# Queue order behind the first block group: exponentials, gates, row sums, and split last stores

**Profile.** One profiled execution on the slowest core, in us unless ns is written; L12 is line 12 of the kernel. 1 busy time (PEld: TensorE's weight loads), 2 busy tenths in 40 slices (PEclk: granted clock), 3 DMA queues, 4 the chain that ended last, 5 costly groups with the idle time before them and its releaser, 6 DMA issues.

```text
span 474.0 us, 11635 instructions
## 1 busy us (share of the span) xinstructions
PE 429.8 (91%) x4478; PEld 243.5 (51%) x4480; DVE 289.5 (61%) x795; ACT 369.3 (78%) x503; POOL 169.2 (36%) x166
## 2 busy tenths in 40 slices
PE   6996989999899999999999989999998779889893
PEld 6885233433454645546455434444344567776573
DVE  5799988814335334343252222367768999969946
ACT  2866999996788797887978989999993577778221
POOL 4059200030230320303200016777720677605771
PEclk9798799999999999999999989999999999999988
DMA  6302032179478788797880534222210366732122
GB/s 164 90 2 46 1 46 46 29 160 366 149 209 289 252 279 242 205 309 235 284 235 32 194 113 133 52 73 70 55 47 1 107 172 180 142 54 63 51 73 77
DMA packets 61424, 63.15 MB, mean 133 GB/s; under 512 B 16109, under 2 KB 42250, under 8 KB 61370
## 3 DMA queue, kind: packets, MB, share of 16 engines
q1 hardware_dynamic: 56644, 53.36, 36.7%
q0 software_dynamic: 4320, 8.86, 9.1%
q10 hardware_dynamic: 406, 0.20, 0.1%
HBM read 52.74 MB, written 7.01 MB: 126 GB/s over the span
## 4 chain that ended last, share of the span: by engine, by line
PE 41%; ACT 21%; DVE 19%; issue 10%; DMA 6%; POOL 3%; POOLq 0%; DVEq 0%; ACTq 0%
PE bank L1646 14%; ACT region_b L695 13%; PE scores L1632 6%; DMA region_b<-xn_rows,slot_token 4%; PE scores L1704 4%; PE scores L1692 3%; ACT xn L701 3%; PE bank L1714 2%; POOL region_b L538 2%; ACT L695 2%; PE bank L2009 2%; ACT L701 2%; PE bank L1669 2%; DVE region_a L1332 1%; PE scores L1999 1%
## 5 line engine op out<-in xcount | busy, mean ns | idle before, releaser
L695 ACT ACTIVATE region_b<-scores 128x1024 f32<-128x1024 f32 x256 | 241.2, 1053 | 35.1 <-PE scores L1632 34.2
L1646 PE MATMUL bank<-region_b 128*16 128x256 f32 x2048 | 138.6, 387 | 2.1 <-DVE av_out L990 1.9
L519 POOL DMA_INDIRECT region_a<-xn_rows,slot_token x32 | 32.5, 1014 | 154.7 <-DVE h_rows L1088 103.6
L1632 PE MATMUL scores<-region_b 32*128 32x512 f16 x512 | 71.8, 392 | 10.0 <-ACT region_b L695 6.9
L1646 PEld LDWEIGHTS bank<-region_b 128*16 128x16 f32 x2048 | 46.9, 96 | 58.7 <-issue 32.4
L1632 PEld LDWEIGHTS scores<-region_b 32*128 32x128 f16 x512 | 18.7, 91 | 69.7 <-ACT region_b L695 44.6
L538 POOL DMA_INDIRECT region_b<-xn_rows,slot_token x31 | 35.0, 1128 | 30.1 <-DVE slot_token L1281 21.0
L1088 DVE COPY h_rows<-scores 128x512 f32<-128x512 f32 x32 | 22.1, 692 | 24.7 <-PE scores L1692 24.7
L1104 DVE TENSOR_TENSOR slots_io<-bank,region_a 128x512 f32<-128x512 f32 x8 | 5.5, 692 | 51.1 <-PE bank L1714 51.1
L1692 PE MATMUL scores<-region_a,slots_io 128*64 128x512 f32 x128 | 32.8, 610 | 0.2
L1714 PE MATMUL bank<-region_a,xn 128*64 128x128 f32 x512 | 32.4, 280 | 0.4 <-issue 0.4
(11 more groups left out here) (315 smaller groups left out, 680.1 us busy)
## 6 DMA issues: line engine op xcount, KB each, us to landing
region_a<-in_L_ffn_w SPq DMA_DIRECT2D x64, 512.0 KB, 6.0
region_b<-in_L_ffn_W SPq DMA_DIRECT2D x31, 128.0 KB, 2.3
region_a<-in_L_ffn_b SPq DMA_DIRECT2D x17, 128.0 KB, 2.7
slot_out<-slots_io SPq DMA_DIRECT2D x8, 256.0 KB, 8.2
y_out<-region_b SPq DMA_DIRECT2D x7, 256.0 KB, 2.7
region_a<-in_L_attn_x SPq DMA_DIRECT2D x4, 256.0 KB, 4.4
xn_rows<-xn SPq DMA_DIRECT2D x1, 1024.0 KB, 5.1
region_a<-in_L_ffn_W SPq DMA_DIRECT2D x1, 1024.0 KB, 6.0
```

The source lines that it names most:

```text
L519: g.indirect_dma_start(ring_in[m % RING], None, xn_rows, bass.IndirectOffsetOnAxis(IDX[:, m:m + 1], 0), bounds_check=T - 1, oob_is_err=Tru ...
L695: a.activation(PR[:, n % PBUF, 2 * h:2 * h + 2, :], S[:, 2 * pair:2 * pair + 2, :], ACT.Exp, scale=SCALE).then_inc(s["exp_done"], 1)
L1632: last = mm(S[:, 2 * PAIR_OF[half] + j % 2], KT[head, hg, keys], QT[head, hg, BLK * c:BLK * c + BLK], start=True, stop=True)
L1646: last = mm(AV[32 * j:32 * j + VW, cols], VA[:, tile, HG * (g % NHG) + j, :], PR[:, st % PBUF, j, cols], start=(st == 0 and half == 0), st ...
```

**Starting point.**

| | before |
|---|---|
| median of 3 runs | 476.34 us (475.45 to 477.72) |
| the profiled execution | 475.74 us |
| its span in the trace | 474.0 us |
| TensorE busy | 429.8 us (91%) |
| ScalarE busy | 369.3 us (78%) |
| VectorE busy | 289.5 us (61%) |
| GpSimd busy | 169.2 us (36%) |

**Reference program.**

```python
x = L0_attn_x                                    # (2, 1024, 128)
xn = _layernorm(x)
x = x + _L0_attn_ref(xn, ...) + _L0_ffn_ref(xn, ...)
xn = _layernorm(x)
# _L1_attn_ref: rvk = xn @ W_rvk.T; k, v through a recurrence along the sequence;
#               out = (sigmoid(r) * wkv) @ W_out.T
# _L1_ffn_ref:  probs = softmax(xn @ Wg); the top two of 8 experts;
#               sum over both of p * (relu(xn @ W1[e] + b1[e]) @ W2[e] + b2[e])
x = x + _L1_attn_ref(xn, ...) + _L1_ffn_ref(xn, ...)
```

**Change tried.** TensorE, ScalarE, VectorE and SyncE get some of the same pieces in another order, the last block group gets another PSUM bank (4 for 7), and the store of the third chunk is split in two halves of two tiles. The expert numbers that `block_down` needs are read in the middle of `block_up`, no longer ahead of the transposes. On TensorE the gates of chunk 1 move from place 10 to place 14; on ScalarE the exponentials of chunk 2 move to earlier places and the gates of chunk 1 from 11 to 14.

```diff
 SyncE:
-            for c in (0, 1, 3, 2):
-                ...
-                sp.dma_start(out_v[:, CH * c:CH * c + CH, :], BASE[:, CH * c:CH * c + CH, :]).then_inc(out_done[c % 2], 16)
+            for c in range(2):
+                sp.wait_ge(s["rows_done"], CH // 2 * (c + 1))
+                sp.wait_ge(s["fin_sb"], c + 1)
+                store_out(CH * c, CH * c + CH, out_done[0])
+            sp.wait_ge(s["rows_done"], 5)
+            sp.wait_ge(s["fin_sb"], 3)
+            store_out(2 * CH, 2 * CH + 2, out_done[0])
+            sp.wait_ge(s["acc_done"], E1)
+            sp.wait_ge(s["fin_sb"], NC)
+            store_out(CH * SPARSE, NT, out_done[1])
+            sp.wait_ge(s["rows_done"], 6)
+            store_out(2 * CH + 2, 3 * CH, out_done[1])
 ScalarE:
             def block_rows(g):
+                bank = 4 if g == GROUPS - 1 else 7
...
+                if u == 4:
+                    state_exps(2)
                 if u == 7:
                     after_norm(NC - 1)
-                    state_exps(2)
+                    output_exps(2)
                 if u == 9:
                     keys(3)
-                    output_exps(2)
-                if u == 11:
-                    gates_cols(1)
+                if u == 10:
                     gate_exps(2)
                 if u == 14:
+                    gates_cols(1)
                     state_exps(3)
 VectorE:
             time_mix(3)
+            time_mix_out(2)
             top_gates(2)
             masked_gates(2)
             dve.wait_ge(s["g_ready"], 3)
             gate_parts(slice(ST_TILES, NT), CH)
-            time_mix_out(2)
             time_mix_end(2)
             mixed(1)
             time_mix_states(3)
+            accumulate(0)
             time_mix_out(3)
-            accumulate(0)
+            accumulate(1)
+            mixed(2)
             time_mix_end(3)
-            mixed(2)
-            accumulate(1)
             accumulate(2)
             rows_combined(0)
             accumulate(3)
             rows_combined(1)
+            rows_combined(2)
             accumulate(4)
             mixed(3)
+            rows_combined(3)
             accumulate(5)
-            rows_combined(2)
+            rows_combined(4)
             accumulate(6)
-            rows_combined(3)
             accumulate(7)
-            rows_combined(4)
             rows_combined(5)
 TensorE:
             def turn_blocks(g):
-                experts[g] = [pe.value_load(...) for b in group_blocks(g)]
             def block_up(g):
                 for k in range(HC1):
+                    if k:
+                        experts[g] = [pe.value_load(...) for b in group_blocks(g)]
             def block_down(g):
+                bank = 4 if g == GROUPS - 1 else 7
+                if g == GROUPS - 1:
+                    pe.wait_ge(s["xg_sb"], GROUPS)
-                if g:
+                elif g:
                     pe.wait_ge(s["sy_sb"], g)
             def down2(e):
-                    pe.wait_ge(s["sy_sb" if e else "xg_sb"], GROUPS)
+                    pe.wait_ge(s["sy_sb"], GROUPS)
             def slot(u):
-                if u == 10:
+                if u == 14:
                     gates_out(1)
-                if u == 14:
                     finish(1)
```

More of the change, by code:

```diff
@@ L449, in _, with store_out @@
                     load_blocks(g + WRING)
-            for c in (0, 1, 3, 2):
[L451 to L454, removed]
-                sp.wait_ge(s["fin_sb"], c + 1)
-                sp.dma_start(out_v[:, CH * c:CH * c + CH, :], BASE[:, CH * c:CH * c + CH, :]).then_inc(out_done[c % 2], 16)
-            for a in range(2):
-                sp.wait_ge(out_done[a], 16 * NC // 2)
+            def store_out(first, last_tile, done):
+                sp.dma_start(out_v[:, first:last_tile, :], BASE[:, first:last_tile, :]).then_inc(done, 16)
+            for c in range(2):
+                sp.wait_ge(s["rows_done"], CH // 2 * (c + 1))
+                sp.wait_ge(s["fin_sb"], c + 1)
+                store_out(CH * c, CH * c + CH, out_done[0])
[7 more added lines that the diff above has]
+            store_out(2 * CH + 2, 3 * CH, out_done[1])
+            sp.wait_ge(out_done[0], 16 * 3)
+            sp.wait_ge(out_done[1], 16 * 2)
         @block.gpsimd
@@ L779, in block_rows @@
                 n = len(group_blocks(g))
-                a.activation(YB[:, g % 2, 0:n, :].rearrange("p i d -> p (i d)"), ps[7][:, 0:P * n], ACT.Copy).then_inc(s["sy_sb"], 1)
+                a.activation(YB[:, g % 2, 0:n, :].rearrange("p i d -> p (i d)"), ps[bank][:, 0:P * n], ACT.Copy).then_inc(s["sy_sb"], 1)
             def relus(e):
@@ L1956, in turn_blocks @@
                     pe.wait_ge(s["mw_in"], 32)
-                experts[g] = [pe.value_load(EBU[0:1, b:b + 1], min_val=0, max_val=E1 - 1) for b in group_blocks(g)]
                 for i, b in enumerate(group_blocks(g)):
@@ L1971, in block_up @@
                 for k in range(HC1):
+                    if k:
+                        experts[g] = [pe.value_load(EBU[0:1, b:b + 1], min_val=0, max_val=E1 - 1) for b in group_blocks(g)]
                     for i in range(n):
@@ L1986, in block_down @@
                     for k in range(HC1):
-                        last = mm(ps[7][:, cols], HS[:, g % 2, k, cols], w2[:, k, :],
+                        last = mm(ps[bank][:, cols], HS[:, g % 2, k, cols], w2[:, k, :],
                                   start=(k == 0), stop=(k == HC1 - 1))
```

**After the run.** The edit cost 2.0% of the run time.

| | before | changed |
|---|---|---|
| median | 475.89 us (4 runs, 475.3 to 477.7) | 486.0 us (4 runs, 482.2 to 487.4) |
| ratio | | 1.0204 (95% interval 1.0164 to 1.0245) |
| the profiled execution, its span | 475.74, 474.0 us | 487.04, 485.3 us |
| TensorE busy | 429.8 us | 431.3 us |
| last transposes of the attended rows to first dense up pass | 56.65 us (373.06 to 429.71) | 71.50 us (372.27 to 443.77) |

The change is 2% slower. TensorE does the same work. The dense part, the passes over the eight experts, is 2.8 us shorter, as the change meant it to be, but the block groups ahead of it take 14.9 us more.

A forecast was written before the change was run, and what follows sets the result against it. The end was taken as set by TensorE's dense expert passes, then VectorE's sums and the store. Gains of 3.7 + 0.3 + 1.3 = 5.3 us gave 471.0, raised to 471.3 us for new waits, range 469.3 to 474.0.

The forecast's parts named there:

- the sum: Whole kernel: gains of 3.7 + 0.3 + 1.3 = 5.3 us give 471.0, set at 471.3 us for new waits.
- a way to no gain: TensorE: moved gates and reads inside the up pass open pauses; two of 3.7 us, near 478.5 us; chance slower 0.04.
- The pause in the dense part: TensorE's 2.13 us pause at 448.94 and the slow passes behind it go: 3.7 us on the path.
- the wait for the second accumulation: Dense experts: TensorE waits for an accumulation behind a reciprocal on VectorE; moving accumulations ahead removes 2.1 us.
- two slow passes behind it: Dense experts: one down and one up pass after the pause regain normal speed, 0.8 + 0.8 us.
- An earlier start of the dense part: Dense experts start only about 0.3 us sooner, as TensorE then waits for the moved gates of chunk 1.
- the other bank: Last block group: takes away the 0.89 us wait before the last down pass of the blocks.
- the earlier exponentials: ScalarE, chunk 2: with them the row gathers should start about 1.5 us sooner.
- one row sum less behind the last accumulation: VectorE at the end: one of two row sums moves ahead of the last accumulation, 1.3 us less.
- the last gather should not bind: Kernel end: the last gather, issued by 463.70 before and earlier now, should not set the end; no time counted.

**Why the prediction was wrong.**

**The main cause.** The prediction was 471.3 us, and 486.0 was measured against 475.9 before. The cause is one line of the diff: the expert numbers of each block group are read into TensorE's registers between the two halves of the up pass (the first of the two matmul stages of a group), no longer ahead of the transposes. With that line alone put back the changed kernel took 473.0 us; with that line alone moved the kernel before took 486.6. The step that failed is the sum: it held no term for the reads. They were named, together with the moved gates, as a way to no gain, with two pauses of 3.7 us, slow passes included, and a chance of 4% that it would end slower. There were eight pauses, 12.7 us together, 5.0 us more in passes behind them that ran at the lower of TensorE's two clocks, and 1.0 us of other busy time; against these the block groups lost 3.8 us of other waits that they had before, and came out 14.9 us longer. With the line put back the time lies inside the forecast range (469.3 to 474.0), but by a gain of 2.9 us where some 5 were forecast.

**How it could have been seen.** One read takes 0.64 us on TensorE's queue, and the four of a group took 2.5 to 2.8 us in the trace before and 2.5 to 2.9 in the changed kernel, by their register instructions. Before, most of that ran under matmuls issued ahead of them, such as a down pass. It may not have been free there either: the first transpose of each of the eight groups started 0.05 to 0.10 us behind the end of the last read, and TensorE stood idle 3.7 us in all ahead of six of them, which the profile puts down to issue and to gathers. In the changed kernel these waits are gone (it waits 0.9 us in all ahead of those transposes, twice for a gather), and longer ones are open: between the halves only 1.16 us of work stands ahead (0.94 in the last group of three), so 1.3 to 1.8 us stay uncovered, eight times. With the reads behind both halves 2.05 us stood ahead and the time was 480.1 us in one run. The Trainium skill, "DMA: Bandwidth & Descriptors", section "Latency and other measured facts", states a floor of about 600 ns for `tensor_load`. The 0.64 us from read to read is close to it; the record of the load alone is 0.30 us, below it, and here the measurement decides. The Trainium skill, "Advanced Engine Details and Errata", section "Sequencer Loop", has the sequencer push engine instructions into a queue and execute control instructions itself, while other engine instructions can be read and queued. The trace agrees with the first part: the reads ran beside matmuls that stood ahead of them. For the matmuls behind these reads it does not bear out the second: none started before the last read was done (420.62 us, where that read ended at 420.56).

**The pause in the dense part.** Forecast: the wait for the second accumulation (2.1 us) and two slow passes behind it (1.6 us) go. Right: with the reads put back TensorE's dense part started at the same point as before and ran without a pause at the full clock, 32.9 us instead of 37.1, which is 4.1 less against 3.7. The changed kernel shows the same 32.9 us, but proves less: there the dense part starts 14 us later, and with only the reads moved, which makes it 10.8 us later, the pause shrank from 2.1 to 0.7 us under the old order as well.

**An earlier start of the dense part.** Forecast 0.3 us, from the other bank and the earlier exponentials. With the reads put back the block groups took 56.73 us against 56.65 before, counted from the transposes ahead of them. But these transposes ran in part at the lower clock in that trace (granted clock 0.72 over 372 to 378 us, where it was 1.00 before). Counted from the first up pass it was 51.98 us against 52.29, 0.3 us less, as forecast; this rests on one trace of the kernel before. The row gathers started 1.6 us sooner (429.63 against 431.25), where 1.5 was forecast.

**The end.** Forecast: one row sum less behind the last accumulation, 1.3 us, and "the last gather should not bind". The first went the right way and was larger: with the reads put back VectorE finished 2.0 us sooner behind TensorE's last pass (2.53 against 4.51 us), 1.3 for the sum and 0.7 because the last accumulation no longer stood behind earlier sums, and 6.2 us sooner in all. The second was wrong, and it is the other step that failed. The gather's data bound nobody, but GpSimd's last instruction, a DRAIN, ends 8.7 us behind its last gather, and the program ends no sooner. Before, that was at 472.4 us, hidden 1.4 us ahead of SyncE's. The gathers moved 1.5 us forward, so the end could come 1.4 + 1.5 = 2.9 us sooner and no more: with the reads put back the trace ended at 471.16 instead of 474.02. With four gathers less the time fell by a further 3.9 us; with the stores of before put back it did not move.

**What ScalarE's order did.** With the exponentials of chunk 2 put back and the reads left inside the up pass the kernel took 485.5 us, so they are not the cause. The changed kernel's own runs spread over 5.2 us (before: 2.4 over as many), and which passes ran at the lower clock differed from trace to trace: in three stretches of the block groups in the changed kernel, in two with only the reads moved, and in three with the exponentials put back, the first of which began ahead of any read. Why the clock fell behind some of these pauses and not behind others was not tried.

**What to carry to other kernels.**

A register read on TensorE's queue has a price that no busy time shows; put it behind enough issued work of that engine to cover it, never between two halves of a pass on the critical path. Idle time that a profile puts down to issue or to a transfer can be such a read: look at when the register instructions end. When a diff moves an instruction without a busy time, price it from its own records before calling it free. Ahead of a forecast for the end of a kernel, ask of every engine when it is done, those off the critical path too: the one with the second latest end caps the gain.

**What the runs showed of the hardware.**

- A read of one number from SBUF into a TensorE register took 0.64 us in series (0.30 for the TENSOR_LOAD, 0.15 for the register operations, the rest between them). The first TENSOR_LOAD of a group took 0.30 to 0.69 us in the changed kernel.
- GpSimd's DRAIN at the end of the program ended 8.7 us behind the issue of its last indirect gather in seven traces and 8.4 us behind it in the one with four gathers less, also where VectorE had used the last gathered rows 5.8 us before (with the reads put back). What it waits for was not tried.
- In the three kernels with pauses of 1.2 to 1.9 us between runs of matmuls, TensorE's granted clock was at its lower level in part of the stretches behind them (0.64 to 0.76 on average over 4 to 6 us) and not in others; with the reads put back it stayed at 1.00 over 378 to 430 us, and so it did over all block groups with the reads behind the up pass, where the pauses ahead of the down passes were 0.8 to 1.3 us.
